# Token mixing of two FFNs as a difference: one shifted copy on ScalarE, one subtraction on VectorE, mixes read from SBUF

## Chip, cores and metric

One Trainium2 chip; the kernel runs on 1 of its cores. The metric is the device time of one execution in microseconds (us), given as the median of the runs shown.

## What is computed

One "macaron" block on x of shape (8, 1024, 256) in float32: an FFN with token mixing (half its output is added to x), a linear attention with a layer norm of its own behind it, and the same FFN again. The FFN, with a layer norm in front, is the part that the change touches:

```
x_prev = concat([zeros((B, 1, C)), x[:, :-1, :]], axis=1)
xr = mu_r * x + (1.0 - mu_r) * x_prev
xk = mu_k * x + (1.0 - mu_k) * x_prev
r = sigmoid(einsum('btc,dc->btd', xr, W_r))
k = einsum('btc,dc->btd', xk, W_k)
out = r * einsum('btc,dc->btd', square(relu(k)), W_v)
```

## The kernel before, in words

**Tiles and steps.** The work is cut into 32 tiles k = 0 to 31: 8 tiles of 128 tokens along the sequence for each of 4 pairs of batch entries (index p = 0, 1 in the buffers). A tile passes the first FFN (f1), attention, and the second FFN (f2). All engines work on several tiles at once, at fixed lags: in loop step m, PE does the transposes and key product of f1 for tile m, attention parts of tiles m-1 to m-4, and f2 of tiles m-5 and m-4. Each engine has three lists of calls written out by hand: fill, body (a loop, two steps per turn, steps 8 to 31), drain. An engine runs its list in order; semaphores hold it until what it needs is there and what it overwrites has been read.

**Token mixing.** `ffn_T` on PE transposes the normalised tile (f.h) into PSUM bank T: channels on 128 partitions, two channel halves c, two entries p, 128 tokens t. f1, f2 and attention share bank T (psT1, psT2, psTA). `previous_part` on ACT puts (1 - mu) times that, shifted by one token, into `f.w` in SBUF: 129 columns, column 0 from `f.carry` (the last token of the tile before), columns 1 to 128 from PSUM, four copies of 128x256 (line 913: key and gate, two channel halves each). Then it stores the last column as the next carry. `mix` on DVE (line 1251) adds mu times the PSUM tile and the first 128 columns of f.w: two instructions of 128x256 for xk, two for xr. PE may overwrite bank T when both mixes are done (`mixed_f1`, `mixed_f2`). The factors omuk and omur are made once by `mixing_factors`.

**What hangs on the mixes.** `ffn_K` (line 414, bank K) reads xk, `ffn_R` (bank R; line 414 for f2, line 421 for f1 in the loop) reads xr. In the loop, f1's xr is first split into two parts by ACT (line 935) and POOL (`low_part`, line 1666, f_xr_s).

**Order on DVE in the loop** (`body`): f2 mixes xk and xr; gate of f1 (line 1261, needs PE's bank_V and ACT's tanh); attention residual (line 1346, y); statistics of x1 (lines 1213 to 1218, needs POOL's x1 sum); f1 mixes xk and xr; statistics of y; centring of y (line 1358, z); x2 sum (line 1370); statistics of x2; q feature (line 1311, qf); biases, statistics of x; gate of f2; attention's output normalisation (lines 1333 to 1339, den first, needs PE's state products of line 657); state mask (line 1318, sp); k feature (line 1304); causal mask (line 1326, am).

**Order on POOL in the loop:** factors of y, low part of xr, factors of x2, factors of x (each a few instructions of two columns, lines 1630 to 1641), low part of ka, `states` (lines 1706 to 1712, needs DVE's sp), `x3_sum` (line 1679), `x1_and_beta` (line 1696, x1b), `x1_sum` (line 1673, needs DVE's f1 gate), `h2_and_bo` (line 1687, h2b), factors of x1. All these `tensor_tensor` calls read SBUF.

**Order on ACT in the loop:** tanh f2, relu and square f1, block-diagonal k, high part of ka, normalise x2, exp k, mask v, `previous_part` f2, evacuate output, tanh f1, normalise x, exp q, `previous_part` f1, relu and square f2, normalise x1, evacuate h2T, high part of xr.

Of the kernel before, what the change touches and what calls it, by code (L numbers as in the profile page):

```python
# [7 lines left out]
ALU = mybir.AluOpType  # L8
# [7 lines left out]
def macaron_program(nc, x, Wq, bq, Wk, bk, Wv, bv, Wc, We, Wo, bo, gamma, beta, W_r, W_k, W_v, mu_r, mu_k, out):  # L16
# [31 lines left out]
    with ctx:  # L48
        def sb(name, *shape):
            return ctx.enter_context(nc.sbuf_tensor(name, list(shape), F32))  # L50
# [25 lines left out]
        omur, omuk = sb("omur", P, CI), sb("omuk", P, CI)  # L76
# [114 lines left out]
        mu_ready = sem("mu_ready")  # L191
# [162 lines left out]
        def _(pe):  # L354
# [518 lines left out]
        def _(act):  # L873
# [112 lines left out]
            def fill():  # L986
                normalise_x(0, 0)
                previous_part(0, 0, f1, psT1)
# [4 lines left out]
                previous_part(1, 1, f1, psT1)  # L993
# [6 lines left out]
                previous_part(2, 0, f1, psT1)  # L1000
# [5 lines left out]
                previous_part(3, 1, f1, psT1)  # L1006
# [14 lines left out]
                previous_part(4, 0, f1, psT1)  # L1021
# [14 lines left out]
                previous_part(0, 0, f2, psT2)  # L1036
# [3 lines left out]
                previous_part(5, 1, f1, psT1)  # L1040
# [12 lines left out]
                previous_part(1, 1, f2, psT2)  # L1053
# [3 lines left out]
                previous_part(6, 0, f1, psT1)  # L1057
# [13 lines left out]
                previous_part(2, 0, f2, psT2)  # L1071
# [3 lines left out]
                previous_part(7, 1, f1, psT1)  # L1075
# [7 lines left out]
            def body(stage):  # L1083
                stage(r_tanh, 6, f2)
                stage(k_relu, 1, f1)
                stage(k_square, 1, f1)
                stage(block_diagonal_k, 3)
                stage(high_part, 1, f1, "ka", "vp")
                stage(normalise_x2, 5)
                stage(exp_k, 2)  # L1090
                stage(mask_v, 2)
                stage(previous_part, 5, f2, psT2)
# [4 lines left out]
                stage(previous_part, 0, f1, psT1)  # L1097
                stage(k_relu, 5, f2)
                stage(k_square, 5, f2)
                stage(normalise_x1, 1)  # L1100
                stage(evacuate_h2T, 1)
                stage(high_part, 0, f1, "xr", "rp")

            def drain():
# [6 lines left out]
                previous_part(27, 1, f2, psT2)  # L1111
# [12 lines left out]
                previous_part(28, 0, f2, psT2)  # L1124
# [9 lines left out]
                previous_part(29, 1, f2, psT2)  # L1134
# [5 lines left out]
                previous_part(30, 0, f2, psT2)  # L1140
# [4 lines left out]
                previous_part(31, 1, f2, psT2)  # L1145
# [8 lines left out]
        def _(dve):  # L1154
            v = nc.vector

            def mixing_factors():

                dve.wait_ge(mu_loaded, MU_ALL)
                v.tensor_scalar(omuk[:], muk[:], -1.0, 1.0, ALU.mult, ALU.add)  # L1160
                v.tensor_scalar(omur[:], mur[:], -1.0, 1.0, ALU.mult, ALU.add).then_inc(mu_ready, 1)
# [212 lines left out]
            def fill():  # L1374
                x_statistics(0, 0)
                x_statistics(1, 1)
                mix(0, 0, f1, psT1, "xr", 1, mur, "rp")
# [6 lines left out]
                x_statistics(3, 1)  # L1384
                mix(1, 1, f1, psT1, "xk", 0, muk, "kp")
# [6 lines left out]
                x_statistics(4, 0)  # L1392
                mix(2, 0, f1, psT1, "xr", 1, mur, "rp")
# [6 lines left out]
                k_feature(0, 0)  # L1400
                mix(3, 1, f1, psT1, "xk", 0, muk, "kp")
# [13 lines left out]
                x1_statistics(3, 1)  # L1415
                mix(4, 0, f1, psT1, "xk", 0, muk, "kp")
# [15 lines left out]
                k_bias(3, 1)  # L1432
                mix(0, 0, f2, psT2, "xr", 1, mur, "rp")
# [6 lines left out]
                q_bias(3, 1)  # L1440
                mix(5, 1, f1, psT1, "xr", 1, mur, "rp")
# [10 lines left out]
                mask_state(3, 1)  # L1452
                mix(1, 1, f2, psT2, "xk", 0, muk, "kp")
# [7 lines left out]
                x1_statistics(5, 1)  # L1461
                mix(6, 0, f1, psT1, "xk", 0, muk, "kp")
# [39 lines left out]
            def drain():  # L1502
                mix(26, 0, f2, psT2, "xr", 1, mur, "rp")
# [3 lines left out]
                x1_statistics(30, 0)  # L1507
                mix(31, 1, f1, psT1, "xk", 0, muk, "kp")
# [11 lines left out]
                mask_state(29, 1)  # L1520
                mix(27, 1, f2, psT2, "xk", 0, muk, "kp")
# [18 lines left out]
                centre_y(29, 1)  # L1540
                mix(28, 0, f2, psT2, "xk", 0, muk, "kp")
# [12 lines left out]
                y_statistics(30, 0)  # L1554
                mix(29, 1, f2, psT2, "xr", 1, mur, "rp")
# [7 lines left out]
                gate(29, 1, f2)  # L1563
                mix(30, 0, f2, psT2, "xr", 1, mur, "rp")
# [3 lines left out]
                x2_statistics(31, 1)  # L1568
                mix(31, 1, f2, psT2, "xk", 0, muk, "kp")
# [262 lines left out]
```

## Time and profile before

| what | value |
|---|---|
| median of 3 runs | 679.93 us (679.33 to 680.65) |
| the profiled execution's own time | 677.85 us |
| its span | 676.1 us |
| PE busy | 657.7 us (97%) |
| DVE busy | 513.1 us (76%) |
| ACT busy | 465.2 us (69%) |
| POOL busy | 428.3 us (63%) |
| granted TensorE clock, mean | 0.997 |

The span is one execution from its first to its last instruction as the hardware profiler saw it. "Busy" sums the time in which an engine had an instruction running; neighbours on DVE and ACT overlap by a little, so two instructions take less than twice one. DVE is VectorE, ACT ScalarE, POOL GpSimd, PE TensorE's matmuls. In a timeline, "x2" joins two like instructions, the second number is the length of both together, and the bracket at the end gives idle time before them and what ended it.

### The profile page before, as it was taken

How to read it: one execution, taken by the hardware profiler on the slowest of the kernel's cores; microseconds unless marked ns; L12 is line 12 of the kernel's file. 1: busy time of each engine (PE TensorE's matmuls, PEld its weight loads, DVE VectorE, ACT ScalarE, POOL GpSimd, SP SyncE). 2: the span in 40 equal slices, each digit the busy share in tenths (PEclk: the TensorE clock that was granted, in tenths of full speed). 3: DMA queues.
4: the chain of work that ended last, by engine and by line, in shares of the span. 5: the costliest groups of instructions: out<-in, count | busy, mean ns of one | idle time of the engine just before them, and what ended most of it. 6: DMA issues, size and time to landing. Idle time of an engine off the chain costs nothing.

```text
span 676.1 us, 29289 instructions
## 1 busy us (share of the span) xinstructions
PE 657.7 (97%) x11335; PEld 584.2 (86%) x11335; DVE 513.1 (76%) x1458; ACT 465.2 (69%) x1172; POOL 428.3 (63%) x755
## 2 busy tenths in 40 slices
PE   8799999999899999999999999999999999999997
PEld 7688788888899899999989999998999999988775
DVE  4657757887788888788888878888787888867773
ACT  4566666686677787777778777777777777765523
POOL 4834545675767676776767667766766776665331
PEclk9989999999999999999999999999999999999999
DMA  6110100111110111111011111101111111000201
GB/s 178 59 18 9 12 10 20 32 37 39 41 25 21 37 37 38 39 39 37 10 36 37 37 39 39 39 11 33 37 37 39 39 39 24 21 22 21 59 2 47
DMA packets 64681, 23.56 MB, mean 35 GB/s; under 512 B 46592, under 2 KB 64640, under 8 KB 64640
## 3 DMA queue, kind: packets, MB, share of 16 engines
q1 hardware_dynamic: 63936, 22.83, 13.9%
q8 instruction: 28, 0.46, 0.3%
q10 hardware_dynamic: 704, 0.16, 0.1%
q14 instruction: 13, 0.11, 0.1%
HBM read 12.36 MB, written 10.62 MB: 34 GB/s over the span
## 4 chain that ended last, share of the span: by engine, by line
PE 93%; issue 2%; DVE 2%; POOL 1%; ACT 1%; DMA 1%; SPq 0%; DVEq 0%; POOLq 0%; ACTq 0%
PE bank_K L414 16%; PE bank_R L414 10%; PE bank_V L414 9%; PE bank_R L589 9%; PE bank_B L414 8%; PE bank_T L501 7%; PE bank_R L421 5%; PE bank_B L628 5%; PE bank_V L421 5%; PE bank_A L622 5%; PE bank_A L414 4%; PE bank_B L657 4%; PE bank_K L606 2%; PE bank_B L501 2%; DMA wr_raw<-in_L_ffn_W_r_dram 1%
## 5 line engine op out<-in xcount | busy, mean ns | idle before, releaser
L414 PE MATMUL bank_K<-f_xk,wkT 128*128 128x256 f32 x512 | 122.8, 383 | 2.3 <-DVE f_xk L1251 2.3
L913 ACT ACTIVATE f_w<-bank_T,omuk 128x256 f32<-128x256 f32 x128 | 53.7, 471 | 88.3 <-PE bank_T L501 88.3
L414 PEld LDWEIGHTS bank_K<-f_xk,wkT 128*128 128x128 f32 x512 | 95.3, 192 | 15.8 <-issue 3.1
L414 PE MATMUL bank_V<-wvT,f_ka 128*128 128x256 f32 x316 | 75.3, 380 | 0.3 <-issue 0.3
L414 PE MATMUL bank_R<-wrT,f_xr 128*128 128x256 f32 x312 | 74.2, 381 | 0.7 <-DVE f_xr L1251 0.7
L1251 DVE SCALAR_TENSOR_TENSOR f_xk<-bank_T,muk,f_w 128x256 f32<-128x256 f32 x128 | 55.9, 478 | 18.9 <-ACT f_w L913 17.5
L1673 POOL TENSOR_TENSOR x<-x_in,f_t 128x512 f32<-128x512 f32 x32 | 40.7, 1272 | 40.7 <-DVE f_t L1261 40.7
L414 PEld LDWEIGHTS bank_R<-wrT,f_xr 128*128 128x128 f32 x312 | 56.8, 190 | 9.5 <-DVE f_xr L1251 0.9
L414 PEld LDWEIGHTS bank_V<-wvT,f_ka 128*128 128x128 f32 x316 | 57.3, 190 | 7.4 <-issue 0.9
L589 PE MATMUL bank_R<-h2T,wkvq 128*32 128x128 f32 x2048 | 62.5, 274 | 0.0
L414 PE MATMUL bank_B<-wo_p,attnT 128*128 128x256 f32 x256 | 60.9, 380 | 1.1 <-ACT attnT L978 1.0
L589 PEld LDWEIGHTS bank_R<-h2T,wkvq 128*32 128x32 f32 x2048 | 54.1, 110 | 4.4 <-issue 1.2
L1251 DVE SCALAR_TENSOR_TENSOR f_xr<-bank_T,mur,f_w 128x256 f32<-128x256 f32 x128 | 55.4, 474 | 1.0 <-ACT f_w L913 1.0
L1666 POOL TENSOR_TENSOR f_xr_s<-f_xr,f_xr_s 128x512 fp32r<-128x512 f32 x25 | 32.0, 1282 | 35.8 <-ACT f_xr_s L935 35.8
L913 ACT ACTIVATE f_w<-bank_T,omur 128x256 f32<-128x256 f32 x128 | 53.8, 480 | 0.0
L1261 DVE SCALAR_TENSOR_TENSOR f_t<-f_th,bank_V 128x512 f32<-128x512 f32 x63 | 43.0, 683 | 14.1 <-issue 6.2
L414 PEld LDWEIGHTS bank_B<-wo_p,attnT 128*128 128x128 f32 x256 | 46.3, 190 | 7.3 <-ACT attnT L978 1.9
L939 ACT ACTIVATE f_relu<-bank_K 128x512 f32<-128x512 f32 x64 | 37.8, 591 | 21.3 <-PE bank_K L414 21.3
L1679 POOL TENSOR_TENSOR x<-x,f_t 128x512 f32<-128x512 f32 x31 | 39.9, 1286 | 18.6 <-DVE f_t L1261 18.6
L1687 POOL TENSOR_TENSOR h2b<-h,bo_rep 128x512 f32<-128x512 f32 x32 | 40.7, 1272 | 12.3 <-DVE y L1346 10.7
L1709 POOL TENSOR_TENSOR st<-sp,st 128x204 f32<-128x204 f32 x32 | 20.0, 625 | 43.9 <-DVE sp L1318 43.5
L1632 POOL TENSOR_TENSOR f_rstd<-f_veps,neg_half 128x2 f32<-128x2 f32 x64 | 44.4, 694 | 5.0
(145 smaller groups left out, 1630.4 us busy)
## 6 DMA issues: line engine op xcount, KB each, us to landing
x_in<-in_L_attn_x_dram SPq DMA_DIRECT2D x32, 256.0 KB, 2.8
out_dram<-x SPq DMA_DIRECT2D x31, 256.0 KB, 2.1
v_scratch<-vaug SPq DMA_DIRECT2D x64, 34.0 KB
vbd<-v_scratch SPq DMA_DIRECT2D x128, 16.0 KB, 2.2
wk_raw<-in_L_ffn_W_k_dram SPq DMA_DIRECT2D x1, 256.0 KB, 3.6
wr_raw<-in_L_ffn_W_r_dram SPq DMA_DIRECT2D x1, 256.0 KB, 4.2
wv_raw<-in_L_ffn_W_v_dram SPq DMA_DIRECT2D x1, 256.0 KB, 4.6
wq_raw<-in_L_attn_Wq_dram SPq DMA_DIRECT2D x1, 256.0 KB, 3.0
```

Source lines behind the costliest of these rows:

```text
L414: last = mm(out_of, lhs_of(ci), rhs_of(ci), start=ci == 0, stop=ci == CI - 1)
L421: last = mm(out_of, lhs_of(hl, ci), rhs_of(hr, ci), start=n == 0, stop=n == len(terms) - 1)
L501: last = tr(ps[:, ci, p, :], src[:, p, ci * P:(ci + 1) * P], ident[:])
L589: last = mm(psQ[o:o + C, g, :], wkvq[:, ci, w:w + C], h2T[:, ci, p, :], start=ci == 0, stop=ci == CI - 1, skip_group_check=True, tile_posi ...
L913: last = activation(f.w[:, i, ci, :, 1:], ps[:, ci], ACT.Identity, scale=omu[:, ci:ci + 1])
L939: activation(f.relu[:].rearrange("q c p t -> q (c p t)"), bank_K[:, :], ACT.Relu).then_inc(f.s["relu"], 1)
L1251: last = v.scalar_tensor_tensor(out=f.mixed[name][:, q, ci], in0=ps[:, ci], scalar=mu[:, ci:ci + 1], in1=f.w[:, i, ci, :, 0:P], op0=ALU.mu ...
L1261: v.scalar_tensor_tensor(out=f.t1[:], in0=f.th[:], scalar=1.0, in1=psV, op0=ALU.add, op1=ALU.mult).then_inc(f.s["t1"], 1)
L1632: g_.tensor_tensor(rstd[:], veps[:], neg_half[:], ALU.pow).then_inc(s[names[1]], 1)
L1673: g_.tensor_tensor(x1[:, q], x_in[:, k % NT], f1.t1[:], ALU.add).then_inc(f1.s["y"], 1)
L1679: g_.tensor_tensor(x3[:, q], x2[:, q], f2.t1[:], ALU.add).then_inc(f2.s["y"], 1)
L1687: g_.tensor_tensor(h2b[:, q], h2[:], bo_rep[:].unsqueeze(1).broadcast_to([P, 2, D]), ALU.add).then_inc(A["h2b"], 1)
```

## The change

ACT copies the transposed tile once, unscaled and shifted by one token, into `f.hs` (`previous_token`). DVE subtracts the shifted tile from the PSUM tile into `f.d` (`difference`, a new call ahead of each tile's first mix), and each mix is then mu * d + hs, with both tensors in SBUF. PE may overwrite bank T when the subtraction is done. omuk, omur and the semaphore mu_ready go. Nothing else moves in any of the lists. The diff, cut to its core (the renamed calls on ACT and the further `difference` lines in fill and drain are left out):

```diff
-            f.w = sb(f"{n}_w", P, 2, CI, 2, P + 1)
-            f.carry = sb(f"{n}_carry", P, NT + 1, 2 * CI * 2)
+            f.hs = sb(f"{n}_hs", P, CI, 2, P + 1)
+            f.d = sb(f"{n}_d", P, CI, 2, P)
+            f.carry = sb(f"{n}_carry", P, NT + 1, CI * 2)
...
             def mixed_f1(k):
-                evacuated(f1.s["xk"], k)
-                evacuated(f1.s["xr"], k)
+                evacuated(f1.s["d"], k)
...
-            def previous_part(k, q, f, ps):
+            def previous_token(k, q, f, ps):
 
                 n = k % NT
                 if has(k - 1):
                     act.wait_ge(f.s["xk"], upto(k - 1))
                     act.wait_ge(f.s["xr"], upto(k - 1))
                     act.wait_ge(f.s["carry"], upto(k - 1))
-                elif f is f1:
-                    act.wait_ge(mu_ready, 1)
-                columns = f.w[:].rearrange("q i c p t -> q (i c p) t")
+                columns = f.hs[:].rearrange("q c p t -> q (c p) t")
                 activation(columns[:, :, 0], f.carry[:, n], ACT.Copy)
                 act.wait_ge(f.s["hTp"], upto(k))
-                for i, omu in enumerate((omuk, omur)):
-                    for ci in range(CI):
-                        last = activation(f.w[:, i, ci, :, 1:], ps[:, ci], ACT.Identity, scale=omu[:, ci:ci + 1])
-                last.then_inc(f.s["w"], 1)
+                activation(f.hs[:, :, :, 1:], ps, ACT.Copy).then_inc(f.s["w"], 1)
                 act.wait_ge(f.s["w"], upto(k))
                 activation(f.carry[:, n + 1], columns[:, :, P], ACT.Copy).then_inc(f.s["carry"], 1)
...
             def mixing_factors():
 
                 dve.wait_ge(mu_loaded, MU_ALL)
-                v.tensor_scalar(omuk[:], muk[:], -1.0, 1.0, ALU.mult, ALU.add)
-                v.tensor_scalar(omur[:], mur[:], -1.0, 1.0, ALU.mult, ALU.add).then_inc(mu_ready, 1)
...
+            def difference(k, q, f, ps):
+
+                dve.wait_ge(f.s["w"], upto(k))
+                v.tensor_tensor(f.d[:], ps, f.hs[:, :, :, 0:P], ALU.subtract).then_inc(f.s["d"], 1)
+
             def mix(k, q, f, ps, name, i, mu, product):
 
-                dve.wait_ge(f.s["w"], upto(k))
+                dve.wait_ge(f.s["d"], upto(k))
                 if has(k - 2):
                     dve.wait_ge(f.s[product], upto(k - 2))
                 for ci in range(CI):
-                    last = v.scalar_tensor_tensor(out=f.mixed[name][:, q, ci], in0=ps[:, ci], scalar=mu[:, ci:ci + 1],
-                                                  in1=f.w[:, i, ci, :, 0:P], op0=ALU.mult, op1=ALU.add)
+                    last = v.scalar_tensor_tensor(out=f.mixed[name][:, q, ci], in0=f.d[:, ci], scalar=mu[:, ci:ci + 1],
+                                                  in1=f.hs[:, ci, :, 0:P], op0=ALU.mult, op1=ALU.add)
                 last.then_inc(f.s[name], 1)
...
             def body(stage):
+                stage(difference, 6, f2, psT2)
                 stage(mix, 6, f2, psT2, "xk", 0, muk, "kp")
                 stage(mix, 6, f2, psT2, "xr", 1, mur, "rp")
                 stage(gate, 2, f1)
                 stage(attention_residual, 5)
                 stage(x1_statistics, 2)
+                stage(difference, 1, f1, psT1)
                 stage(mix, 1, f1, psT1, "xk", 0, muk, "kp")
                 stage(mix, 1, f1, psT1, "xr", 1, mur, "rp")
```

## Rows read from the trace of the kernel before

**Rows 1.** Part 1 of the page: busy time and share of each engine

```profile
PE 657.7 (97%) x11335; PEld 584.2 (86%) x11335; DVE 513.1 (76%) x1458; ACT 465.2 (69%) x1172; POOL 428.3 (63%) x755
```

**Rows 2.** Two neighbouring loop steps: length, busy time by engine, clock, DMA share, GB/s

```profile
333.05:352.68 19.63, 19.63 (x369) 17.79 (x361) 16.16 (x46) 14.70 (x37) 13.77 (x25) 1.00 0.15 34
352.68:372.30 19.62, 19.62 (x370) 17.81 (x361) 15.85 (x46) 14.62 (x37) 13.88 (x23) 1.00 0.14 34
```

**Rows 3.** What PE waited for: total us, times, longest

```profile
PE bank_T L501 <- ACT h L884: 2.6, 2, 1.8
...
PE bank_K L414 <- DVE f_xk L1251: 2.3, 3, 0.9
...
PE bank_B L414 <- ACT attnT L978: 1.0, 1, 1.0
```

**Rows 4.** Timeline of PE in the two steps: start us, length us, what

```profile
336.19 1.67 PE L421 MATMUL bank_V<-wv_s,f_ka_s 128*128 128x256 f32 x12
...
343.42 1.89 PE L414 MATMUL bank_K<-f_xk,wkT 128*128 128x256 f32 x8
...
363.06 1.89 PE L414 MATMUL bank_K<-f_xk,wkT 128*128 128x256 f32 x8
```

**Rows 5.** Timeline of DVE in the two steps, same columns

```profile
333.05 0.19 DVE L1333 TENSOR_SCALAR den<-bank_B 128x32 f32<-128x32 f32 x1 [1.04 <-PE bank_B L657]
...
334.82 1.22 DVE L1326 TENSOR_TENSOR am<-bank_A,causal 128x1024 f32<-128x1024 f32 x1
...
336.20 0.88 DVE L1251 SCALAR_TENSOR_TENSOR f_xk<-bank_T,muk,f_w 128x256 f32<-128x256 f32 x2 [0.16 <-ACT f_w L913]
...
337.96 0.69 DVE L1261 SCALAR_TENSOR_TENSOR f_t<-f_th,bank_V 128x512 f32<-128x512 f32 x1
...
341.66 0.88 DVE L1251 SCALAR_TENSOR_TENSOR f_xk<-bank_T,muk,f_w 128x256 f32<-128x256 f32 x2 [0.31 <-ACT f_w L913]
...
354.44 1.22 DVE L1326 TENSOR_TENSOR am<-bank_A,causal 128x1024 f32<-128x1024 f32 x1
...
355.94 0.87 DVE L1251 SCALAR_TENSOR_TENSOR f_xk<-bank_T,muk,f_w 128x256 f32<-128x256 f32 x2 [0.27 <-ACT f_w L913]
...
361.29 0.88 DVE L1251 SCALAR_TENSOR_TENSOR f_xk<-bank_T,muk,f_w 128x256 f32<-128x256 f32 x2
```

**Rows 6.** Timeline of POOL in the two steps

```profile
335.66 1.30 POOL L1679 TENSOR_TENSOR x<-x,f_t 128x512 f32<-128x512 f32 x1
...
336.90 1.31 POOL L1696 TENSOR_TENSOR x1b<-x,beta_rep 128x512 f32<-128x512 f32 x1
...
355.29 1.29 POOL L1679 TENSOR_TENSOR x<-x,f_t 128x512 f32<-128x512 f32 x1
```

**Rows 7.** POOL and DVE side by side, late in a step and once in the fill

```profile
346.98 1.27 POOL L1666 TENSOR_TENSOR f_xr_s<-f_xr,f_xr_s 128x512 fp32r<-128x512 f32 x1 [1.61 <-ACT f_xr_s L935]
...
347.35 1.45 DVE L1311 SCALAR_TENSOR_TENSOR qf<-yq,eq 128x512 f32<-128x512 f32 x1
...
348.21 0.65 POOL L1638 TENSOR_TENSOR f_negm<-f_mv,neg_one 128x2 f32<-128x2 f32 x1
...
125.85 1.90 DVE L1370 SCALAR_TENSOR_TENSOR x<-z,y_rstd,x1b 128x256 f32<-128x256 f32 x2 [0.67 <-POOL y_rstd L1632]
...
125.99 1.48 POOL L1666 TENSOR_TENSOR f_xr_s<-f_xr,f_xr_s 128x512 fp32r<-128x512 f32 x1 [0.27 <-ACT f_xr_s L935]
```

**Rows 8.** Groups of instructions by form: busy us, mean ns of one

```profile
L913 ACT ACTIVATE f_w<-bank_T,omuk 128x256 f32<-128x256 f32 x128 | 53.7, 471 | 88.3 <-PE bank_T L501 88.3
...
L939 ACT ACTIVATE f_relu<-bank_K 128x512 f32<-128x512 f32 x64 | 37.8, 591 | 21.3 <-PE bank_K L414 21.3
...
L1297 DVE TENSOR_TENSOR yq<-bank_R,bq1T 128x512 f32<-128x512 f32 x32 | 22.1, 689 | 6.6 <-PE bank_R L589 5.1
...
L1358 DVE SCALAR_TENSOR_TENSOR z<-y,y_mv,gamma_rep 128x256 f32<-128x256 f32 x64 | 28.6, 486 | 0.9
...
L1632 POOL TENSOR_TENSOR a_rstd<-a_veps,neg_half 128x2 f32<-128x2 f32 x32 | 22.6, 706 | 2.5
```

More of the change, by code:

```diff
@@ L75, in macaron_program @@
         mur, muk = sb("mur", P, CI), sb("muk", P, CI)
-        omur, omuk = sb("omur", P, CI), sb("omuk", P, CI)
         ident = sb("ident", P, P)
@@ L987, in fill @@
                 normalise_x(0, 0)
-                previous_part(0, 0, f1, psT1)
+                previous_token(0, 0, f1, psT1)
                 normalise_x(1, 1)
@@ L992, in fill @@
                 k_square(0, 0, f1)
-                previous_part(1, 1, f1, psT1)
+                previous_token(1, 1, f1, psT1)
                 normalise_x(2, 0)
@@ L999, in fill @@
                 evacuate_h2T(0, 0)
-                previous_part(2, 0, f1, psT1)
+                previous_token(2, 0, f1, psT1)
                 normalise_x(3, 1)
@@ L1005, in fill @@
                 exp_q(0, 0)
-                previous_part(3, 1, f1, psT1)
+                previous_token(3, 1, f1, psT1)
                 k_relu(2, 0, f1)
@@ L1020, in fill @@
                 evacuate_h2T(2, 0)
-                previous_part(4, 0, f1, psT1)
+                previous_token(4, 0, f1, psT1)
                 evacuate_output(0, 0)
@@ L1035, in fill @@
                 normalise_x2(0, 0)
-                previous_part(0, 0, f2, psT2)
+                previous_token(0, 0, f2, psT2)
                 evacuate_output(1, 1)
@@ L1039, in fill @@
                 normalise_x(6, 0)
-                previous_part(5, 1, f1, psT1)
+                previous_token(5, 1, f1, psT1)
                 normalise_x1(4, 0)
@@ L1052, in fill @@
                 exp_q(4, 0)
-                previous_part(1, 1, f2, psT2)
+                previous_token(1, 1, f2, psT2)
                 evacuate_output(2, 0)
@@ L1056, in fill @@
                 block_diagonal_k(3, 1)
-                previous_part(6, 0, f1, psT1)
+                previous_token(6, 0, f1, psT1)
                 k_relu(1, 1, f2)
@@ L1070, in fill @@
                 exp_k(5, 1)
-                previous_part(2, 0, f2, psT2)
+                previous_token(2, 0, f2, psT2)
                 evacuate_output(3, 1)
@@ L1074, in fill @@
                 mask_v(5, 1)
-                previous_part(7, 1, f1, psT1)
+                previous_token(7, 1, f1, psT1)
                 k_relu(2, 0, f2)
@@ L1091, in body @@
                 stage(mask_v, 2)
-                stage(previous_part, 5, f2, psT2)
+                stage(previous_token, 5, f2, psT2)
                 stage(evacuate_output, 4)
@@ L1096, in body @@
                 stage(exp_q, 2)
-                stage(previous_part, 0, f1, psT1)
+                stage(previous_token, 0, f1, psT1)
                 stage(k_relu, 5, f2)
@@ L1110, in drain @@
                 normalise_x2(27, 1)
-                previous_part(27, 1, f2, psT2)
+                previous_token(27, 1, f2, psT2)
                 r_tanh(31, 1, f1)
@@ L1123, in drain @@
                 normalise_x2(28, 0)
-                previous_part(28, 0, f2, psT2)
+                previous_token(28, 0, f2, psT2)
                 exp_k(31, 1)
@@ L1133, in drain @@
                 evacuate_output(30, 0)
-                previous_part(29, 1, f2, psT2)
+                previous_token(29, 1, f2, psT2)
                 normalise_x2(30, 0)
@@ L1139, in drain @@
                 k_square(29, 1, f2)
-                previous_part(30, 0, f2, psT2)
+                previous_token(30, 0, f2, psT2)
                 k_relu(30, 0, f2)
@@ L1144, in drain @@
                 normalise_x2(31, 1)
-                previous_part(31, 1, f2, psT2)
+                previous_token(31, 1, f2, psT2)
                 k_relu(31, 1, f2)
@@ L1376, in fill @@
                 x_statistics(1, 1)
+                difference(0, 0, f1, psT1)
                 mix(0, 0, f1, psT1, "xr", 1, mur, "rp")
@@ L1384, in fill @@
                 x_statistics(3, 1)
+                difference(1, 1, f1, psT1)
                 mix(1, 1, f1, psT1, "xk", 0, muk, "kp")
@@ L1392, in fill @@
                 x_statistics(4, 0)
+                difference(2, 0, f1, psT1)
                 mix(2, 0, f1, psT1, "xr", 1, mur, "rp")
@@ L1400, in fill @@
                 k_feature(0, 0)
+                difference(3, 1, f1, psT1)
                 mix(3, 1, f1, psT1, "xk", 0, muk, "kp")
@@ L1415, in fill @@
                 x1_statistics(3, 1)
+                difference(4, 0, f1, psT1)
                 mix(4, 0, f1, psT1, "xk", 0, muk, "kp")
@@ L1432, in fill @@
                 k_bias(3, 1)
+                difference(0, 0, f2, psT2)
                 mix(0, 0, f2, psT2, "xr", 1, mur, "rp")
@@ L1440, in fill @@
                 q_bias(3, 1)
+                difference(5, 1, f1, psT1)
                 mix(5, 1, f1, psT1, "xr", 1, mur, "rp")
@@ L1452, in fill @@
                 mask_state(3, 1)
+                difference(1, 1, f2, psT2)
                 mix(1, 1, f2, psT2, "xk", 0, muk, "kp")
@@ L1461, in fill @@
                 x1_statistics(5, 1)
+                difference(6, 0, f1, psT1)
                 mix(6, 0, f1, psT1, "xk", 0, muk, "kp")
@@ L1502, in drain @@
             def drain():
+                difference(26, 0, f2, psT2)
                 mix(26, 0, f2, psT2, "xr", 1, mur, "rp")
@@ L1507, in drain @@
                 x1_statistics(30, 0)
+                difference(31, 1, f1, psT1)
                 mix(31, 1, f1, psT1, "xk", 0, muk, "kp")
@@ L1520, in drain @@
                 mask_state(29, 1)
+                difference(27, 1, f2, psT2)
                 mix(27, 1, f2, psT2, "xk", 0, muk, "kp")
@@ L1540, in drain @@
                 centre_y(29, 1)
+                difference(28, 0, f2, psT2)
                 mix(28, 0, f2, psT2, "xk", 0, muk, "kp")
@@ L1554, in drain @@
                 y_statistics(30, 0)
+                difference(29, 1, f2, psT2)
                 mix(29, 1, f2, psT2, "xr", 1, mur, "rp")
@@ L1563, in drain @@
                 gate(29, 1, f2)
+                difference(30, 0, f2, psT2)
                 mix(30, 0, f2, psT2, "xr", 1, mur, "rp")
@@ L1568, in drain @@
                 x2_statistics(31, 1)
+                difference(31, 1, f2, psT2)
                 mix(31, 1, f2, psT2, "xk", 0, muk, "kp")
```

6 lines of the change are left out of this document (2 added, 4 removed).

## The prediction, made before the change was run

> **What bounds the kernel now.** I read the busy shares first: PE is busy 97% of the span, DVE 76%, ACT 69%, POOL 63% [rows 1]. Then busy time by stretch, cut at two steps of the main loop: a step takes 19.62 us and PE is busy in all of it, at a granted clock of 1.00, while DVE works 16.0, ACT 14.7 and POOL 13.8 us [rows 2]. The loop runs 24 such steps (k from 8 to 31), 471 of the 676.1 us. In the list of what PE waited for there is nothing inside the loop; its few waits lie at both ends [rows 3]. So work taken off ACT buys nothing in the loop, and work put on DVE costs nothing until some result of DVE comes later than PE reaches it. The question is how much slack each edge from DVE to PE has.
>
> The timelines of PE and DVE give it. The tightest edge is the mix xk of the first FFN (f1). Its two instructions begin at 341.66 and take 0.88, so they end at 342.54; PE begins the product that reads them at 343.42 [rows 4, 5]. In the next step it is 361.29 + 0.88 = 362.17 against 363.06. Taking 0.08 for the signal, the slack is 0.80 us in either kind of step (the loop body holds two). Before this edge DVE runs almost without a pause from the end of PE's state product: den at 333.05 (DVE had waited 1.04 for PE), ..., am at 334.82, the f2 mixes at 336.20, the f1 gate at 337.96 [rows 5]. The gate's own input, PE's value product, ends at 336.19 + 1.67 = 337.86 [rows 4], so the gate starts now as soon as it can. From the gate the chain goes on through POOL's x1 sum and DVE's x1 statistics to the f1 mix. Whatever delays the gate delays the f1 mix by as much.
>
> **What the change does to this chain, part by part.**
> ACT: per token tile and FFN, four copies of 128x256 from PSUM (471 ns each) become one of 128x512, of which the evacuation of the key product is the nearest kind (591 ns) [rows 8]. The hand-over copy at the edge of the tile shrinks from 8 to 4 columns; I cost that at nothing, it is overhead. ACT gains about 1.3 us twice a step, all beside PE. What it gives the chain is that its waits for f_w go: 0.16 and 0.31 in the first step, 0.27 and none in the second [rows 5].
> DVE, new: one subtraction per tile and FFN, a PSUM and an SBUF input of 128x512. The same form costs 689 ns in the query bias [rows 8]; the timeline starts its successor 0.61 later, since neighbours overlap. The first mix must wait for its signal, 0.05 more at a guess of mine from the gap between den and its reciprocal (between 0.0 and 0.1).
> DVE, changed: the four mixes of a tile now read both tensors from SBUF. Alone that is free: the centring of y, with two SBUF tensors and a per-partition scalar at 128x256, means 486 ns [rows 8], against 0.88 for a pair of mixes now. PSUM bank T is released after the subtraction and not after four mixes; no PE wait in the loop stands on that bank, so I cost it at nothing.
> The two factors omuk and omur and their wait go: under half a microsecond in the fill, hidden behind weight transposes.
>
> **Who else is at that memory.** This decides. At 346.98 POOL starts a 128x512 copy-difference and ends at 348.25. DVE's q feature, with two SBUF inputs, starts at 347.35 and takes 1.45 us, ending at 348.80, that is 0.55 behind POOL's end; POOL's next instruction, two columns wide, starts at 348.21 and takes 0.65 instead of 0.20, to 348.86 [rows 7]. Each waited for the other's whole instruction. The fill shows the interleaving: of a pair of two-SBUF instructions at 125.85, 1.90 instead of 0.88 long, the first went through, POOL's (125.99, 1.48 instead of 1.27) waited for it, and the second waited for POOL's [rows 7]. The mixes of today have one input in PSUM and stand beside POOL's sums at their normal length [rows 5, 6]. After the change they are two-SBUF instructions, and the f2 mixes stand exactly beside POOL's two large sums, 335.66 to 336.96 and 336.90 to 338.21 [rows 6].
> The Trainium skill, page "SBUF — State Buffer", section "Who interferes with whom", speaks against the change in the same sense: a DVE instruction with two SBUF inputs contends with a GpSimd instruction that reads SBUF, one with a single SBUF input does not, and the later one blocks fully. Where the trace is milder is in small POOL instructions, below.
>
> First step: am ends 334.82 + 1.22 = 336.04, the subtraction starts about 335.96, so the first mix could start at 336.62. The x3 sum holds it until 336.96; it then needs 0.29 (the 0.55 above is for 512 columns: less 256 at 0.26), to 337.25. The x1b sum goes next, 1.27, to 338.52. Second mix to 338.81, third and fourth at 0.40 spacing, to 339.61; the gate at 339.70 instead of 337.96: **1.74 late**. If x1b gets in before the first mix, the end is the same within 0.1. By the chain, x1 statistics are late by the same 1.74. Then the f1 subtraction: + 0.61 + 0.05 - 0.31 = 0.35. The f1 mix xk ends at 342.54 + 1.74 + 0.35 = 344.63; PE, 0.08 later, is 1.29 behind 343.42.
> Second step: am ends 355.66; mix ready 356.24; x3 sum ends 355.29 + 1.29 = 356.58; mixes end 359.23 by the same intervals, the gate 1.64 late. Subtraction + 0.61 + 0.05 with a gap of 0.12 to absorb: 0.54. The mix ends at 364.35, PE is 1.37 behind 363.06.
> Mean 1.33, and 0.07 for small POOL instructions beside the f1 mixes: **1.40 us a step**. It does not fade: PE's delay carries to the next state product, from which DVE starts the same run again. DVE returns in time, having had 1.04 of idleness there and getting back most of the q feature's 0.8 of blocking, since POOL's copy shifts away from it. 24 x 1.40 = 33.6.
>
> Fill and drain: 16 of the 64 tiles of mixes lie outside the loop. For it: PE waits there behind ACT, 2.6 us on h and 1.0 on attnT [rows 3], and ACT arrives up to 1.3 earlier; in the drain the path from transposes to mixes is some 0.2 shorter where PE waited for a mix, 2.3 us in three places [rows 3]. Against: a subtraction each, and collisions where the order is already that of the loop (the last two steps of the fill, the first of the drain). I take + 1, between - 4 (nearly all of those waits) and + 8 (five tiles at full price and more).
> **Sum:** + 34.6. The profiled execution took 677.85 us for its span of 676.1, 2.1 under the median of 679.93; applied to the median: **714.5 us**. By bounds: a stall of 0.9 to 1.8 a step and those ends give 697 to 731.
>
> **Rivals.**
> (a) Small POOL instructions block too. Beside the f1 mixes run four factor instructions, of which a_rstd takes 706 ns [rows 8]. If it held a mix for its whole length, the stall would be 2.03: 24 x 2.03 + 1 = 50, giving 730. Against it: the centring of y stands beside a like one in the loop and still means 486 [rows 8]. That is the skill's rule of the same section to the letter (the loser blocks for the whole instruction). Chance 0.08.
> (b) A second collision. The x2 mixes move to about 347.5 to 348.4 and POOL's f_xr_s to about 348.3; if it falls between the pair as in the fill [rows 7], DVE loses 1.27 more, reaches den 0.2 to 0.6 after PE, and becomes the bound: stall about 1.8, 24 x 1.8 + 1 = 44, giving 724. Chance 0.15.
> (c) No blocking of these mixes at all (the row of the q feature has no per-partition scalar; but the pair of the fill has one, which speaks against). Then only subtractions count: 0.45 + 0.35 = 0.80 against a slack of 0.80, and 0.34 + 0.54 = 0.88 in the other: 24 x 0.04 = 1, giving 681. Chance 0.07.
> (d) Faster: ACT's relief in the fill. If the f1 mix is less than 0.80 late, the loop stays at 19.62 a step, and what is left is ACT being 1.3 us earlier in front of 3.6 us of PE waits [rows 3]: about 3 back, 677. The point that decides is 0.80 us of delay at 341.66; I find 2.1. Chance 0.05.
>
> **How the numbers follow.** Forecast 0.62, (a) 0.08, (b) 0.15, (c) 0.07, (d) 0.05, anything else slower 0.03. About 0.2% (1.4 us) can be told from no change. Faster: (d), 0.05. Same: most of (c), 0.05. Slower: 0.90. The range takes in the forecast's bounds and most of (b) and (a): 697 to 733.
>
> **What would show it.** Step length about 21.0 us with PE idle once in it, before the f1 key product, released by DVE's f_xk, in both kinds of step; the f1 gate 1.7 late; among the f2 mixes one of about 0.6 and one of about 1.5 us, and POOL's x1b longer than 1.31; ACT busy some 80 us less, DVE more by 44 of subtraction and by about 1.5 of blocked time a step. The prediction is wrong if steps stay at 19.6, if mixes keep 0.48 beside POOL's sums, or if PE's new wait stands at another place (attention's transpose or den).

## The result, and the profile after

The changed kernel takes **708.96 us** (median of 4 runs, 704.94 to 711.04) against 679.63 us for the kernel before: ratio 1.0433, 95% interval 1.0384 to 1.0482. It is 29.3 us slower, with 714.5 forecast.

Part 1 of the page of the changed kernel, busy us, share of the span, instructions:

```profile
PE 665.6 (94%) x11335; PEld 583.8 (82%) x11335; DVE 563.9 (80%) x1520; ACT 407.2 (58%) x980; POOL 438.3 (62%) x755
```

ACT gave up 58 us of work (I had said 80, counting overlapped copies at full length). DVE took 51 more, where I had put 44 for the subtractions and about 1.5 a step, 36, for blocking: the mixes grew by 30 (their two groups from 111.3 to 141.3), and the q feature, no longer blocked, gave 12 back (35.4 to 23.6). PE fell from 97% to 94% [rows 1]. Two neighbouring loop steps by stretch (us, then busy PE, PEld, DVE, ACT, POOL, granted clock, DMA share, GB/s):

```profile
349.04:369.70 20.66, 19.85 (x355) 17.72 (x354) 17.69 (x49) 12.89 (x32) 13.89 (x24) 1.00 0.13 32
369.70:390.30 20.60, 19.81 (x355) 17.69 (x354) 17.31 (x48) 12.86 (x32) 14.40 (x24) 1.00 0.13 32
```

A step is 20.6 us long and PE has a hole of 0.8 in it, at full clock, where before there was none [rows 2]. Measured from one output transpose of PE to the next, the 22 distances inside the loop are 19.6 us each before and 20.6 to 20.7 after, mean 19.61 and 20.65: **1.04 us a step**. What PE waited for (total us, times, longest):

```profile
PE bank_K L413 <- DVE f_xk L1246: 23.2, 27, 1.9
...
PE bank_T L498 <- ACT h L881: 2.3, 2, 1.8
PE bank_R L413 <- DVE f_xr L1246: 2.3, 3, 1.4
```

One wait has grown tenfold, 23.2 us in 27 places against 2.3 in 3, and it is the one named in the prediction; PE's waits for ACT's h are almost what they were [rows 3]. One step of the loop, DVE:

```profile
350.16 0.68 DVE L1238 TENSOR_TENSOR f_d<-bank_T,f_hs 128x512 f32<-128x512 f32 x1
350.87 1.98 DVE L1246 SCALAR_TENSOR_TENSOR f_xk<-f_d,muk,f_hs 128x256 f32<-128x256 f32 x2
352.78 0.87 DVE L1246 SCALAR_TENSOR_TENSOR f_xr<-f_d,mur,f_hs 128x256 f32<-128x256 f32 x2
353.57 0.67 DVE L1256 SCALAR_TENSOR_TENSOR f_t<-f_th,bank_V 128x512 f32<-128x512 f32 x1
...
355.91 0.75 DVE L1203 BATCH_NORM_STATS2 a_stats<-x 128x6 f32<-128x256 f32 x2 [1.07 <-POOL x L1686]
...
356.87 0.66 DVE L1238 TENSOR_TENSOR f_d<-bank_T,f_hs 128x512 f32<-128x512 f32 x1
357.56 0.88 DVE L1246 SCALAR_TENSOR_TENSOR f_xk<-f_d,muk,f_hs 128x256 f32<-128x256 f32 x2
```

POOL in the same stretch:

```profile
349.86 1.28 POOL L1692 TENSOR_TENSOR x<-x,f_t 128x512 f32<-128x512 f32 x1
351.10 1.47 POOL L1709 TENSOR_TENSOR x1b<-x,beta_rep 128x512 f32<-128x512 f32 x1
354.54 1.27 POOL L1686 TENSOR_TENSOR x<-x_in,f_t 128x512 f32<-128x512 f32 x1 [1.97 <-DVE f_t L1256]
```

and PE:

```profile
350.38 1.67 PE L420 MATMUL bank_V<-wv_s,f_ka_s 128*128 128x256 f32 x12
...
355.89 1.89 PE L413 MATMUL bank_R<-wrT,f_xr 128*128 128x256 f32 x8
358.59 1.97 PE L413 MATMUL bank_K<-f_xk,wkT 128*128 128x256 f32 x8 [0.81 <-DVE f_xk L1246]
```

Read line by line against [rows 4 to 6]. The subtraction and the first mix start where they were expected. The first mix, 0.56 long instead of 0.48 when its record is taken alone, ends at 351.42, that is 0.28 behind x3's sum (351.14). x1b's sum is held by the first mix (1.47 instead of 1.31), and the second mix is held by x1b's sum until 352.57 and ends 0.28 behind it: a pair of 1.98 us where the pair before took 0.88. The xr pair, with POOL idle, takes 0.87. From the start of PE's value product to the gate it is now 353.57 - 350.38 = 3.19 us, before 337.96 - 336.19 = 1.77: the gate is **1.42 late** against PE. From the gate to f1's first mix it is 3.99 against 3.70, 0.29 more. The mix starts 1.03 before the key product that reads it, formerly 1.76, so 0.73 of slack was used up: 1.42 + 0.29 - 0.73 = 0.98, by which the key product starts late. (The bracket says 0.81: PE's records overlap by 0.16 where nothing stops it. From the product ahead of it, at 355.89, it is 2.70, before 1.73: 0.97.) The step grows by 1.04 because the product behind the hole also takes 0.07 longer: 1.97 instead of 1.89 by its record, and what follows it starts 1.80 and not 1.73 after it. Then DVE is back in time; it waited 1.04 for den in the next step, as before [rows 5].

### The profile page after: what moved, and what is told of

It is laid out like the page before. It is cut to its first block, busy times and chain, and to the rows that moved or that the text cites. A ratio compares the mean times of both kernels' runs of the same rounds, so it can differ in the third digit from the quotient of the medians.

```text
span 707.9 us, 29135 instructions
## 1 busy us (share of the span) xinstructions
PE 665.6 (94%) x11335; PEld 583.8 (82%) x11335; DVE 563.9 (80%) x1520; ACT 407.2 (58%) x980; POOL 438.3 (62%) x755
## 4 chain that ended last, share of the span: by engine, by line
PE 58%; DVE 24%; issue 8%; POOL 7%; DVEq 1%; DMA 1%; ACT 1%; SPq 0%; POOLq 0%
PE bank_K L413 10%; PE bank_V L413 8%; PE bank_R L586 7%; DVE f_xk L1246 5%; PE bank_B L625 5%; POOL x L1686 5%; PE bank_T L498 4%; DVE f_xr L1246 4%; PE bank_A L413 4%; PE bank_B L654 3%; DVE f_d L1238 3%; PE bank_R L420 3%; PE bank_R L413 3%; PE bank_V L420 3%; PE bank_A L619 3%
## 5 line engine op out<-in xcount | busy, mean ns | idle before, releaser
L413 PE MATMUL bank_K<-f_xk,wkT 128*128 128x256 f32 x512 | 124.6, 387 | 23.2 <-DVE f_xk L1246 23.2
L413 PEld LDWEIGHTS bank_K<-f_xk,wkT 128*128 128x128 f32 x512 | 93.6, 192 | 43.8 <-issue 30.8
L906 ACT ACTIVATE f_hs<-bank_T 128x512 f32<-128x512 f32 x64 | 38.3, 598 | 84.3 <-PE bank_T L498 84.3
L1246 DVE SCALAR_TENSOR_TENSOR f_xk<-f_d,muk,f_hs 128x256 f32<-128x256 f32 x128 | 79.3, 660 | 3.2
L1246 DVE SCALAR_TENSOR_TENSOR f_xr<-f_d,mur,f_hs 128x256 f32<-128x256 f32 x128 | 62.0, 525 | 0.3
L881 ACT ACTIVATE h<-x,a_nmr,a_rstd 128x256 f32<-128x256 f32 x64 | 34.9, 593 | 42.8 <-POOL a_nmr L1654 35.1
L1203 DVE BATCH_NORM_STATS2 a_stats<-x 128x6 f32<-128x256 f32 x64 | 24.0, 417 | 29.4 <-POOL x L1686 29.3
L1709 POOL TENSOR_TENSOR x1b<-x,beta_rep 128x512 f32<-128x512 f32 x32 | 45.6, 1426 | 2.2 <-DVE x L1365 2.2
L1679 POOL TENSOR_TENSOR f_xr_s<-f_xr,f_xr_s 128x512 fp32r<-128x512 f32 x25 | 34.8, 1391 | 19.6 <-ACT f_xr_s L927 19.6
```

What stands on the lines that cost most here:

```text
L413: last = mm(out_of, lhs_of(ci), rhs_of(ci), start=ci == 0, stop=ci == CI - 1)
L906: activation(f.hs[:, :, :, 1:], ps, ACT.Copy).then_inc(f.s["w"], 1)
L1709: g_.tensor_tensor(x1b[:, q], x1[:, q], beta_rep[:].unsqueeze(1).broadcast_to([P, 2, D]), ALU.add).then_inc(A["x1b"], 1)
```

## Experiments

A "step" below is the mean distance of PE's output transposes in the loop, read from each run's profile. Ratios are to the kernel before, on the same chip and in the same rounds; its medians beside the experiments were 677.4 to 678.0 us. e1, e2 and e7 mix other values than the reference asks for, in instructions of the same shapes; they serve for the times alone. In e2 and e7 the first of the 22 distances is shorter than the rest (19.60 and 20.00), so the others mean 20.53 and 20.76.

| run | what it is | step us | median us | ratio, 95% interval |
|---|---|---|---|---|
| before | | 19.61 | 679.63 | |
| changed | | 20.65 | 708.96 | 1.0433 [1.0384, 1.0482] |
| e1 | mixes read PSUM again | 19.61 | 682.27 | 1.0059 [1.0035, 1.0083] |
| e2 | kernel before, mixes read SBUF only | 20.49 | 702.18 | 1.0348 [1.0308, 1.0389] |
| e3 | change in f2 alone | 19.98 | 689.83 | 1.0154 [1.0119, 1.0189] |
| e4 | change in f1 alone | 19.61 | 679.81 | 1.0022 [1.0003, 1.0041] |
| e5 | changed, x1b's sum early on POOL | 19.70 | 687.30 | 1.0153 [1.0118, 1.0188] |
| e6 | kernel before, x1b's sum early | 19.60 | 677.56 | 0.9996 [0.9971, 1.0022] |
| e7 | as e1, two subtractions per tile | 20.72 | 716.09 | 1.0564 [1.0532, 1.0596] |
| e8 | as e5, gate between f2's mixes | 20.01 | 693.26 | 1.0253 [1.0212, 1.0294] |

**e1: the second SBUF input taken away, the subtraction kept.**

```diff
-                evacuated(f1.s["d"], k)
+                evacuated(f1.s["xk"], k)
+                evacuated(f1.s["xr"], k)
...
-                    last = v.scalar_tensor_tensor(out=f.mixed[name][:, q, ci], in0=f.d[:, ci], scalar=mu[:, ci:ci + 1],
+                    last = v.scalar_tensor_tensor(out=f.mixed[name][:, q, ci], in0=ps[:, ci], scalar=mu[:, ci:ci + 1],
```

> The changed kernel, but the mixes read their first tensor from PSUM again (so mu times the tile and not mu times the difference is added; bank T is held until the mixes are done). The subtraction stays, the single copy on ACT stays; only the second SBUF input of the mixes goes. A step is the distance of two output transposes of PE in the loop: 19.61 us before, 20.65 in the changed kernel. Theory (the mixes, now with two SBUF inputs, and POOL's sums block one another): a step of 19.6 to 19.8, the pair of f2's xk back at 0.88, PE's wait for f1's xk under 0.2 a step, 681 to 690 us in all. Rival (it is the length of the subtractions on DVE that PE waits for): a step of 20.4 to 20.7 and about 707 us.

The step is 19.61, the step of the kernel before, with the subtraction in place; the total 682.27. Groups of the form, busy us, mean ns | idle before them:

```profile
L1248 DVE SCALAR_TENSOR_TENSOR f_xk<-bank_T,muk,f_hs 128x256 f32<-128x256 f32 x128 | 56.0, 479 | 3.2
```

The page of the changed kernel has, for the same instruction with two SBUF inputs:

```profile
L1246 DVE SCALAR_TENSOR_TENSOR f_xk<-f_d,muk,f_hs 128x256 f32<-128x256 f32 x128 | 79.3, 660 | 3.2
```

479 ns against 660 in the mean. With the subtractions and without the blocking, nothing is lost in the loop; with the blocking gone, the whole 1.04 is gone. The rival (the subtractions' length by itself) falls. How the two act together is seen in e3 and e4.

**e2: the other half of the cut: two SBUF inputs, no subtraction.**

```diff
-                    last = v.scalar_tensor_tensor(out=f.mixed[name][:, q, ci], in0=ps[:, ci], scalar=mu[:, ci:ci + 1],
+                    last = v.scalar_tensor_tensor(out=f.mixed[name][:, q, ci], in0=f.w[:, 1 - i, ci, :, 0:P], scalar=mu[:, ci:ci + 1],
```

> The kernel before, with its four copies on ACT and without any subtraction, but the mixes read both tensors from SBUF (the other half of f.w stands in for the PSUM tile, so the values mixed are others). Theory (blocking): f2's mixes end where POOL's x1b sum lets them, as in the changed kernel, so the f1 gate is about 1.5 late; less the slack of 0.8 that makes 0.7 a step: 20.3 us a step, 22 of which are whole in the loop, 694 to 700 us in all, and x1b's sum at 1.4 or more. Rival (subtractions): 19.6 a step, 680 us.

Timeline of DVE in e2:

```profile
346.77 2.45 DVE L1251 SCALAR_TENSOR_TENSOR f_xk<-f_w,muk 128x256 f32<-128x256 f32 x2 [0.17 <-ACT f_w L913]
...
349.94 0.67 DVE L1261 SCALAR_TENSOR_TENSOR f_t<-f_th,bank_V 128x512 f32<-128x512 f32 x1
```

The pair now takes 2.45 us, the gate starts 1.42 later against PE's value product than before (349.94 - 346.75 = 3.19), exactly as in the changed kernel: the end of f2's mixes is set by POOL's sums and not by when they start. The step is 20.49, 0.88 more than before, where I had expected 0.7; the total, 702.18, lies 2 us above what I had written. PE loses the time in other places, and not before f1's key product. Timeline of PE in e2:

```profile
336.07 0.66 PE L501 MATMUL bank_T<-ident,h 128*128 128x128 f32 x4 [0.35 <-ACT h L884]
...
348.25 1.89 PE L414 MATMUL bank_B<-wo_p,attnT 128*128 128x256 f32 x8
350.25 0.65 PE L501 MATMUL bank_T<-ident,f_h 128*128 128x128 f32 x4
```

The f1 transposes follow the output product after 2.00 us, in the kernel before after 1.73: 0.27 late, because bank T is here still held until both f2 mixes are done, which the change itself had removed. The attention's transposes wait for h (0.35 by the profile, 0.58 by the distance from the key product ahead of them). h needs the four small POOL instructions that make x1's factors, and in e2 those stand beside f1's mixes. Timeline of POOL in e2:

```profile
353.41 0.34 POOL L1638 TENSOR_TENSOR a_negm<-a_mv,neg_one 128x2 f32<-128x2 f32 x1
353.71 0.44 POOL L1630 TENSOR_TENSOR a_veps<-a_mv,eps_ln 128x2 f32<-128x2 f32 x1
354.22 0.83 POOL L1632 TENSOR_TENSOR a_rstd<-a_veps,neg_half 128x2 f32<-128x2 f32 x1
```

In the kernel before they took 0.20, 0.20 and 0.71; all four together take 1.91 here and 1.41 there. From the gate to h it is 5.47 here, and 4.95 in e3, where f1's mixes read PSUM. So most of this wait is blocking too, of another kind: the mixes hold POOL's small instructions. In the changed kernel the first two run beside the subtraction, which has one SBUF input, a_rstd starts ahead of the mixes and keeps its 0.71, and only the last is held (0.26 instead of 0.20). Neither of e2's two stalls is therefore a part of the changed kernel's 1.04: e2 shows that blocking alone costs, not how much of the 1.04 it is.

**e3 and e4: one FFN at a time.** Both versions keep the old `previous_part` and `mix` for the other FFN.

```diff
+            f.is_difference = n == "f2"
...
-                    last = v.scalar_tensor_tensor(out=f.mixed[name][:, q, ci], in0=f.d[:, ci], scalar=mu[:, ci:ci + 1],
-                                                  in1=f.hs[:, ci, :, 0:P], op0=ALU.mult, op1=ALU.add)
+                    last = v.scalar_tensor_tensor(out=f.mixed[name][:, q, ci],
+                                                  in0=f.d[:, ci] if f.is_difference else ps[:, ci],
+                                                  scalar=mu[:, ci:ci + 1],
+                                                  in1=f.hs[:, ci, :, 0:P] if f.is_difference else f.w[:, i, ci, :, 0:P],
+                                                  op0=ALU.mult, op1=ALU.add)
```

> The change in the second FFN alone. Theory: the collision with x3's and x1b's sums is f2's, so the f1 gate is 1.5 late and 0.7 of it gets through: a step of 20.3, 695 to 701 us. Rival (each subtraction counts alike): half of the change's 1.04 a step: 20.1, about 694 us.

> The change in the first FFN alone. Theory: its mixes stand beside small POOL instructions only; its subtraction makes f1's xk 0.3 to 0.55 later, within the slack of 0.8: a step of 19.6 to 19.7, and 679 to 684 us with what fill and drain add. Rival (each subtraction counts alike): 20.1 a step, about 694 us. Second rival (POOL's small factor instructions block a mix for their whole length of 0.7): 19.9 to 20.3 a step.

In e4 (f1 alone) the step is untouched, 19.61, and the total 0.2% up: f1's mixes stand beside POOL's two-column instructions, and those cost next to nothing. Groups of f2's new mixes in e3:

```profile
L1269 DVE SCALAR_TENSOR_TENSOR f_xk<-f_d,muk,f_hs 128x256 f32<-128x256 f32 x64 | 51.5, 844 | 2.2
```

All the blocking is f2's (844 ns in the mean for its xk). But the step of e3 grew by 0.37 and not by 0.7, and its total, 689.83, is 5 us under what I had written. From the gate to f1's first mix it takes 3.29 where the kernel before took 3.70, so 0.41 of the gate's delay is free: f1's mixes used to wait for ACT's copy [rows 5], which is now done before them. In writing e3's expectation I left that out. (The expectations of e5 and e7 split it into 0.31 of ACT and 0.10 of the residual. For this kind of step the traces do not show the second part: x1's statistics start 0.10 behind POOL's x1 sum in the kernel before and in e3. In the loop's other kind of step the gate is 1.32 late and 0.31 of it is free.) With it, and the 0.77 of slack that e3 used, 1.42 - 0.41 - 0.77 = 0.24 opens ahead of f1's key product; another 0.12 follows behind it, where the product and the transposes of h hold up what comes next by 0.07 and 0.05. So the two halves do not add: 0.37 for f2 alone, 0.00 for f1 alone (its subtraction puts the first mix 0.31 later behind the gate, inside the slack), 1.04 together. f1's subtraction is free until f2's collision has used the slack, and is then paid in full: from the gate to the mix 3.98 in the changed kernel and 3.30 in e3.

**e5 and e6: move the other party.** One line moves in POOL's loop list, in the changed kernel (e5) and in the kernel before (e6).

```diff
             def body(stage):
...
+                stage(x1_and_beta, 3)
                 stage(states, 3)
                 stage(x3_sum, 6)
-                stage(x1_and_beta, 3)
```

> The changed kernel with one line moved in POOL's loop list: x1b's sum ahead of the states, into the 1.5 us in which POOL waits for DVE's sp, so that only the end of x3's sum still stands beside f2's mixes. Theory (blocking): the pair of f2's xk takes about 1.2 instead of 1.98, the f1 gate is 0.7 late instead of 1.5; with the f1 subtraction, and after what was free there (0.31 of ACT's copy, 0.10 of the residual), f1's xk is 1.0 late against a slack of 0.8: a step of 19.7 to 19.9, about 691 us in all, since fill and drain keep their order. Rival (something other than that collision): a step still of 20.5 or more, 705 us or more.

> The control of the run above: the same line moved in the kernel before, whose mixes have one input in PSUM. Theory: nothing to unblock, a step of 19.6 and 677 to 681 us. Rival (the place of x1b's sum is worth time by itself): a step or a total lower by as much as in the run above.

Timeline of POOL in e5:

```profile
336.47 1.29 POOL L1709 TENSOR_TENSOR x1b<-x,beta_rep 128x512 f32<-128x512 f32 x1
...
338.96 1.28 POOL L1692 TENSOR_TENSOR x<-x,f_t 128x512 f32<-128x512 f32 x1
```

and of DVE:

```profile
339.85 1.07 DVE L1246 SCALAR_TENSOR_TENSOR f_xk<-f_d,muk,f_hs 128x256 f32<-128x256 f32 x2
...
341.63 0.68 DVE L1256 SCALAR_TENSOR_TENSOR f_t<-f_th,bank_V 128x512 f32<-128x512 f32 x1
```

The mix pair is 1.07, the gate 0.54 late against PE (341.63 - 339.32 = 2.31 against 1.77), and 0.54 + 0.29 - 0.73 = 0.10 gets through, 0.07 more behind the hole. That is one of the loop's two kinds of step, 19.80 long. In the other the pair starts in the last 0.2 of x3's sum and takes 0.88, the gate is 0.29 late, and the step is 19.61. The mean is 19.70, 0.09 more than before; the total, 687.30, is 4 us under what I had written. The line is worth 0.95 us a step in the changed kernel and nothing in the kernel before (e6, ratio 0.9996): its value is only that x1b's sum is out of the way of the mixes.

**e7: where the slack ends.** As e1, with a second subtraction per tile into a buffer that nothing reads.

```diff
+                v.tensor_tensor(f.d2[:], ps, f.hs[:, :, :, 0:P], ALU.subtract)
                 v.tensor_tensor(f.d[:], ps, f.hs[:, :, :, 0:P], ALU.subtract).then_inc(f.s["d"], 1)
```

> As the first run (mixes with one PSUM input, so no blocking), but each subtraction is made twice, the first into a buffer that nothing reads, to see where DVE's slack ends. Theory (slack of the edge to f1's key product): one subtraction per tile makes f1's xk 0.70 late (0.45 at the gate, less 0.10, plus 0.35), within 0.80; two make it 0.61 + 0.61 later still, 1.92, and 1.1 of it gets through: a step of 20.6 to 20.8, 703 to 709 us. Rival (DVE's idle share decides: it is idle 3.5 us of a step, and four subtractions are 2.5): a step of 19.6 to 19.7 and 682 to 686 us.

The step is 20.72, inside the 20.6 to 20.8 of the theory, though DVE still idles in every step (1.01 us ahead of den alone). What PE waited for in e7, total us, times, longest:

```profile
PE bank_K L414 <- DVE f_xk L1250: 27.8, 28, 2.0
```

The first subtraction per tile costs 0.00 a step and the second 1.11. The total, 716.09, is over my 703 to 709: fill and drain took the rest, 12.0 us of the 38.7 by which the span grew.

**e8: a repair by order alone.** As e5, with DVE's gate of f1 ahead of f2's xr mixes in the loop.

```diff
                 stage(mix, 6, f2, psT2, "xk", 0, muk, "kp")
-                stage(mix, 6, f2, psT2, "xr", 1, mur, "rp")
                 stage(gate, 2, f1)
+                stage(mix, 6, f2, psT2, "xr", 1, mur, "rp")
```

> The run with x1b's sum early (step 19.71 us), and DVE's loop list has the f1 gate between f2's xk and xr mixes, so that the gate no longer waits for the xr pair. Order alone says: the gate 0.55 earlier, a step of 19.61. Blocking says that the xr pair now stands where POOL's x1 sum is due: if the sum gets in between the two mixes, the second waits 1.27, the statistics of x1 start no earlier, and the step is 19.7 to 20.1; if both mixes pass first, the sum waits 0.4 and the step is 19.61. Both stand open; total 684 to 696 us.

Timeline of DVE in e8:

```profile
344.71 0.69 DVE L1256 SCALAR_TENSOR_TENSOR f_t<-f_th,bank_V 128x512 f32<-128x512 f32 x1 [0.18 <-issue]
345.31 1.94 DVE L1246 SCALAR_TENSOR_TENSOR f_xr<-f_d,mur,f_hs 128x256 f32<-128x256 f32 x2
347.17 0.68 DVE L1341 TENSOR_TENSOR y<-bank_B,h2b 128x512 f32<-128x512 f32 x1
```

and of POOL:

```profile
345.69 1.27 POOL L1686 TENSOR_TENSOR x<-x_in,f_t 128x512 f32<-128x512 f32 x1 [1.84 <-DVE f_t L1256]
```

The gate is in time, and it releases POOL's x1 sum, which starts at 345.69, between the two xr mixes. The pair takes 1.94 instead of 0.87, the residual and the statistics wait behind it (the statistics start 0.81 behind the sum instead of 0.10), and the step is 20.01: worse than e5. Each reordering of two-SBUF instructions has to be read against POOL's list too. None of the versions beats the kernel before; e6 equals it.

## Point by point: where the prediction was right and what it mis-sized

**The bound and the tight edge.** Right: PE had no hole in the loop, and the new one opened at f1's key product, released by f_xk, once a step.

**The mechanism.** Right, and shown from both sides: subtraction without blocking costs 0.00 (e1), blocking without subtraction 0.88 (e2, at two other waits), and moving one of POOL's two sums away gives 0.95 of the 1.04 back (e5) and nothing where the mixes read PSUM (e6). The rule of the Trainium skill, page "SBUF — State Buffer", section "Who interferes with whom", that a VectorE instruction with two SBUF inputs contends with a GpSimd instruction that reads SBUF, agrees with the trace (660 ns against 479 for f_xk in the mean). That the later one blocks fully, which the prediction cites from the same section, does not hold here to the letter: a mix of 0.48 held x1b's sum for 0.16. Nor do [rows 7] show, as I wrote, that each waited for the other's whole instruction: the two-column one ran 0.65 instead of 0.20 beside a q feature of 1.45.

**The size in the loop.** Mis-sized: predicted 1.33 + 0.07 = 1.40 a step, measured 1.04. By terms, in the first kind of step: start of the first mix and end of x3's sum as predicted. The gate was put 1.74 late and is 1.42. A part of that miss, 0.13: I let x1b's sum end 0.29 + 1.27 = 1.56 behind x3's, and it ends 352.57 - 351.14 = 1.43 behind it, since the first mix held it for 1.47 - 1.31 = 0.16 only; the 1.48 instead of 1.27 in [rows 7] had shown a hold of 0.21. The other part, 0.17: I put 0.89 between the end of the xk pair and the gate, and it was 353.57 - 352.85 = 0.72. I had kept the gap of 0.09 at which the gate stood behind the mixes while it waited for PE; now it overlaps them by 0.08. From gate to f1's mix: 0.35 predicted, 0.29 measured, because the wait for ACT that the subtraction fills was worth 0.39 from start to start and not 0.31. Slack: 0.80 predicted, 0.73 measured. 1.74 + 0.35 - 0.80 = 1.29 became 1.42 + 0.29 - 0.73 = 0.98. The 0.07 for small POOL instructions beside f1's mixes is not there (those pairs take 0.88); another 0.07, which I had not in the sum, is: the product behind the hole.

**Fill and drain.** The mis-sized term, in the other direction: + 1 predicted. The span grew by 31.8; at 24 steps of 1.04 for the loop, 6.8 are left, near the upper bound of 8. By place: 23.0 lie within the 22 distances, 5.8 ahead of them and 3.0 behind, the loop's other two steps included. The relief of ACT bought little: PE's waits for h fell from 2.6 to 2.3 us and for attnT from 1.0 to nothing [rows 3]. What the ends cost more shows in the drain of the changed kernel. PE:

```profile
675.61 1.99 PE L413 MATMUL bank_R<-wrT,f_xr 128*128 128x256 f32 x8 [1.41 <-DVE f_xr L1246]
...
689.98 1.99 PE L413 MATMUL bank_K<-f_xk,wkT 128*128 128x256 f32 x8 [1.94 <-DVE f_xk L1246]
```

and DVE just ahead of the second:

```profile
686.96 0.68 DVE L1238 TENSOR_TENSOR f_d<-bank_T,f_hs 128x512 f32<-128x512 f32 x1
687.68 1.46 DVE L1246 SCALAR_TENSOR_TENSOR f_xr<-f_d,mur,f_hs 128x256 f32<-128x256 f32 x2
689.06 0.87 DVE L1246 SCALAR_TENSOR_TENSOR f_xk<-f_d,muk,f_hs 128x256 f32<-128x256 f32 x2
```

with this on POOL:

```profile
687.19 1.27 POOL L1692 TENSOR_TENSOR x<-x,f_t 128x512 f32<-128x512 f32 x1 [6.65 <-DVE f_t L1256]
```

x3's sum stands in the way here too (the pair takes 1.46 instead of 0.87), and the subtraction is in front of it: PE waits 1.94 at this product, where the kernel before waited 0.63. At the product of 675.61, whose pair of mixes takes 0.88 as before, the wait grew from 0.68 to 1.41, about the length of the subtraction. In e1, which has the subtractions and no blocking, the ends (span less 24 steps) grew by 2.4 us only, 0.6 ahead of the 22 distances and 1.8 behind. So more than half of the 3.0 behind goes with the subtractions, and little of the 5.8 ahead. Of those, 1.1 go with the clock (last section); the rest is not taken apart, and what the blocking has of it stays open.

**The total.** The loop came out 8.6 us under the forecast and the ends 5.8 over it, so the span grew by 31.8 where 34.6 was expected. That the total is nearer than either of its two terms is luck: the two errors offset each other. The medians differ by 29.3: the two profiled executions stand differently to their medians (677.85 is 2.1 under the 679.93 shown, 710.0 is 1.0 over 708.96). That is the other half of the 5.5 us between forecast and result.

**The rivals.** (a) small POOL instructions block for their whole length: no, f1's pair beside a_rstd takes 0.88, and e4's step is unchanged. (b) a second collision with POOL's f_xr_s: no loss for DVE. In the first kind of step they do not meet. In the second POOL's instruction starts at 382.87, beside x2's pair of 382.42, and it is POOL's that is held (1.57 instead of 1.27). x2's pair is 0.88 in both, and DVE meets den with 1.00 to 1.04 to spare. (c) no blocking: no. (d) faster: no; f1's mix was 1.42 + 0.29 = 1.71 late, past its 0.80.

## What to carry to other kernels

Moving one operand of a VectorE instruction from PSUM to SBUF is free on its own row and still not free: if the other tensor is in SBUF too, the instruction and GpSimd's tensor_tensor hold each other up for a large part of their length, and a pair of short ones lets a long one in between (an xk pair of 0.88 became 1.98). Before such a change, lay the two engines' timelines side by side and read what stands next to the instruction; and judge an added instruction by the slack of the one edge that it pushes, not by the engine's idle share: the first 0.66 us subtraction per tile was free in a loop without blocking, the second cost 1.11 a step. Costs on one chain do not add by halves, because slack is spent once.

## What the hardware showed that was not expected

- The first of a pair of mixes (about 0.48 us long in its row) held POOL's next sum for only 0.16 us; POOL's two-column instructions (0.20 to 0.71 us) held a mix for nothing that shows. The exclusion covers less than the whole length of the row in both. The other way round it does show: mixes held a_rstd to 0.83 in e2 and 0.88 in e4, from 0.71.
- A mix with both tensors in SBUF and nothing in its way takes the same time as one with a PSUM input: a pair is 0.87 to 0.88 us in either.
- The granted clock in the fill. Stretches of the changed kernel, columns as above:

```profile
5.00:10.00 5.00, 3.31 (x20) 2.46 (x20) 2.29 (x9) 2.00 (x5) 1.24 (x4) 0.97 0.66 211
10.00:15.00 5.00, 5.00 (x23) 4.17 (x22) 3.75 (x11) 1.24 (x3) 3.80 (x17) 0.69 0.67 184
```

Between 10 and 15 us the clock is 0.69 in the mean, so partly at the lower of its two levels (1.2 and not 2.4 GHz), after 5 us in which PE had been busy for 3.31. The kernel before had 4.11 busy there and 1.00 behind it. From PE's filler products at 10.85 to its first key product it is 3.80 us in the changed kernel and 2.73 in the kernel before, so this is 1.1 us of the 6.8 at the ends. How busy PE was in those 5 us does not settle it: e1 had 3.47 there and e7 3.18, and both show 1.00 between 10 and 15 us. It is one profile of each, and not tried by itself; the changed kernel's runs also spread more, 704.9 to 711.0, and whether the spread comes from there stays open.
